# Attention step with expert routing: order of VectorE's places and gate instructions, and of POOL's scatter, changed

### What is the reference?

```python
x = x + xattn(layernorm(x), ctx, ctx, ...)        # 32 batches of 100 tokens, 361 keys, 16 heads of 16
# then, on layernorm(x):
logits = x2d @ router_w.T + router_b              # 3200 tokens, 16 experts
vals, idx = top_k(logits, 2); gates = softmax(vals)
oh = (idx.reshape(-1)[:, None] == arange(16))
pos = cumsum(oh, axis=0) - 1, taken at idx        # place of the token in its expert's queue
kept = pos < capacity                             # capacity 500
gates = where(kept, gates / (sum(gates * kept) + 1e-9), 0)
slot = idx * capacity + pos                       # the token is put there
out = x + sum over the token's two slots of gate * expert_ffn(packed)[slot]
```

### What was edited?

VectorE: the sum that gives `places` is put between the reciprocal and the product of `o_n`, ahead of the drain; the product `place_of` goes directly behind `o_n`, ahead of maximum 10 (both stood behind it). The last three gate instructions (total, inverse, share) are moved from the end of a step to the next step, behind maxima 4 and 5. POOL: the scatter, with the two small instructions that make its rows, is moved from ahead of `q_l` to behind `k_l`, and so stands directly ahead of the chain for `xn2`.

```diff
@@ POOL, step @@
+                    if st.has("project"):
+                        ... wait q_h;   q_hl[b][:, 1] = q_t - q_hl[b][:, 0]      (q_l)
+                    if st.has("prepare"):
+                        ... wait ctx_h; ctx_l[b] = ctx_in[b] - ctx_h[b]          (ctx_l)
+                    if st.has("project"):
+                        ... wait k_full1; k_l[b] = k_full - k_h[b]               (k_l)
                     if st.has("gate"):
                         b = st.buf("gate")
                         st.after("gate", "gate")
                         ...
                             nc.gpsimd.indirect_dma_start(
                                 tag_table, bass.IndirectOffsetOnAxis(ap=scatter_row[b][:, k:k + 1].bitcast(U32), axis=0),
                                 tag[b][:, k, :], None).then_inc(s_scatter[b], 16)
-                    ... the same three subtractions
                     if st.has("output"):
                         inv_std(st, "output", mv2, rstd2, "mv2")
@@ VectorE @@
-                def count(st):
+                def places_out(st):
                     if st.has("route"):
                         b = st.buf("route")
                         st.after("pf_ps", "route")
                         nc.vector.tensor_tensor(places[b][:], turn[1][0:TOK, 0:2 * EXPERTS].rearrange("p (n e) -> p n e", n=2),
                                                 places[(b - 1) % NB][:, 1:2, :].to_broadcast([TOK, 2, EXPERTS]), ALU.add).then_inc(S["places"], 1)
+                def place_chosen(st):
+                    if st.has("route"):
+                        b = st.buf("route")
                         st.after("places", "route")
                         nc.vector.tensor_tensor(place_of[b][:], chosen[b][:], places[b][:, 0:1, :].to_broadcast([TOK, 2, EXPERTS]), ALU.mult)
+                def count(st):
+                    if st.has("route"):
+                        b = st.buf("route")
                         dve.drain()
                         nc.vector.tensor_reduce(pos[b][:], place_of[b][:], AXIS_X, ALU.add).then_inc(S["pos"], 1)
@@ gate_total, gate_inverse, gate_share: stage "route" becomes "gate" (the batch of the step before) @@
@@ VectorE, step @@
                     peak(st, 4)
+                    gate_total(st)
                     peak(st, 5)
+                    gate_inverse(st)
+                    gate_share(st)
                     peak(st, 6)
...
                         nc.vector.reciprocal(inv_sum[b][:].unsqueeze(2), heads[:, :, DH:DH + 1])
+                    places_out(st)
+                    if st.has("output"):
                         dve.drain()
                         nc.vector.tensor_tensor(o_n[b][:].rearrange("p (h d) -> p h d", h=HEADS), heads[:, :, 0:DH],
                                                 inv_sum[b][:].unsqueeze(2).to_broadcast([TOK, HEADS, DH]), ALU.mult).then_inc(S["on"], 1)
+                    place_chosen(st)
                     peak(st, 10)
                     count(st)
...
                     gate_row(st)
                     gate_part(st)
                     peak(st, 15)
-                    gate_total(st)
-                    gate_inverse(st)
-                    gate_share(st)
```

More of the change, by code:

```diff
@@ L474, in step @@
                                                 ALU.add).then_inc(S["resid"], 1)
+                    if st.has("project"):
+                        b = st.buf("project")
+                        st.after("q_h", "project")
+                        nc.gpsimd.tensor_tensor(q_hl[b][:, 1], q_t[b][:], q_hl[b][:, 0].bitcast(F32), ALU.subtract).then_inc(S["q_l"], 1)
+                    if st.has("prepare"):
+                        st.after("ctx_h", "prepare")
+                        b = st.buf("prepare")
+                        nc.gpsimd.tensor_tensor(ctx_l[b][:], ctx_in[b][:], ctx_h[b][:].bitcast(F32), ALU.subtract).then_inc(S["ctx_l"], 1)
+                    if st.has("project"):
+                        b = st.buf("project")
+                        st.after(f"k_full{KD - 1}", "project")
+                        nc.gpsimd.tensor_tensor(k_l[b][:], k_full[:], k_h[b][:].bitcast(F32), ALU.subtract).then_inc(S["k_l"], 1)
                     if st.has("gate"):
@@ L486, in step @@
                                 tag[b][:, k, :], None).then_inc(s_scatter[b], 16)
[L487 to L498, removed]
                     if st.has("output"):
@@ L702, in gate_total @@
                 def gate_total(st):
-                    if st.has("route"):
-                        b = st.buf("route")
-                        st.after("part", "route")
+                    if st.has("gate"):
+                        b = st.buf("gate")
+                        st.after("part", "gate")
                         nc.vector.scalar_tensor_tensor(weight_sum[b][:], weight[b][:, 1:2], 1e-9, part_sum[b][:], ALU.add, ALU.add).then_inc(S["total"], 1)
                 def gate_inverse(st):
-                    if st.has("route"):
-                        b = st.buf("route")
-                        st.after("total", "route")
+                    if st.has("gate"):
+                        b = st.buf("gate")
+                        st.after("total", "gate")
                         nc.vector.reciprocal(weight_inv[b][:], weight_sum[b][:]).then_inc(S["inverse"], 1)
                 def gate_share(st):
-                    if st.has("route"):
-                        b = st.buf("route")
-                        st.after("inverse", "route")
+                    if st.has("gate"):
+                        b = st.buf("gate")
+                        st.after("inverse", "gate")
                         nc.vector.tensor_tensor(tag[b][:, :, 0:1], weight[b][:].unsqueeze(2),
```

### Where does the old version spend its time?

The page is one execution under the profiler, slowest core; times in us unless marked ns, Lnnn a source line. Parts: engine busy times, 40 slices in busy tenths (PEclk is TensorE's granted clock), DMA queues, the critical chain, the costliest instruction groups (busy, mean ns, idle before and its releaser), DMA issues. The chain is left out here.

```text
span 1048.5 us, 25024 instructions
## 1 busy us (share of the span) xinstructions
PE 926.0 (88%) x8740; PEld 821.0 (78%) x8740; DVE 667.8 (64%) x1695; ACT 591.9 (56%) x1317; POOL 630.7 (60%) x704
## 2 busy tenths in 40 slices
PE   2659999999999999999999824899999999999993
PEld 1658888888888888888887614788998888889993
DVE  3335778787877778787877433456655666556651
ACT  1436667767676767677675422345554555455551
POOL 4834666666676667666663234366666666666645
PEclk9989999999999999999999856999999999999997
DMA  4455656566666656575553304255565555555533
GB/s 120 117 141 133 145 133 155 132 154 131 152 135 148 141 135 152 135 153 133 138 118 78 103 13 127 69 135 126 135 157 132 129 130 136 150 141 136 130 66 40
DMA packets 120044, 131.98 MB, mean 126 GB/s; under 512 B 47634, under 2 KB 101573, under 8 KB 120002
## 3 DMA queue, kind: packets, MB, share of 16 engines
q1 hardware_dynamic: 79036, 110.89, 41.7%
q0 software_dynamic: 37312, 17.19, 10.2%
q10 hardware_dynamic: 3654, 3.34, 1.1%
HBM read 60.30 MB, written 15.37 MB: 72 GB/s over the span
## 5 line engine op out<-in xcount | busy, mean ns | idle before, releaser
L646 DVE TENSOR_REDUCE neg_max<-peak_ps 100x1 f32<-100x362 f32 x512 | 259.4, 528 | 117.5 <-PE peak_ps L850 113.5
L533 ACT ACTIVATE probs<-score_ps 120x400 f32<-120x400 f32 (+1 forms) x384 | 190.7, 508 | 91.9 <-PE score_ps L830 89.4
L850 PE MATMUL peak_ps<-k_all,q_stack 96*100 96x362 f32 x512 | 181.6, 362 | 6.5 <-DVE neg_max L646 5.2
L1239 ACT ACTIVATE hidden<-hid_ps,b_sb 128x500 f32<-128x500 f32 x128 | 86.7, 678 | 168.3 <-PE hid_ps L1178 143.5
L830 PE MATMUL score_ps<-q_stack,k_all 128*120 128x200 f32 (+1 forms) x768 | 157.2, 287 | 16.3 <-DMA q_stack<-neg_max_t 15.9
L830 PEld LDWEIGHTS score_ps<-q_stack,k_all 128*120 128x120 f32 (+1 forms) x768 | 121.5, 185 | 41.7 <-issue 30.0
L1358 POOL DMA_INDIRECT out_x<-rows_out,token x64 | 140.7, 2198 | 18.9 <-issue 18.9
L1315 DVE TENSOR_TENSOR hid_l<-hidden,hid_h 128x500 fp32r<-128x500 f32 x128 | 86.1, 673 | 36.7 <-ACT hid_h L1241 36.0
L1370 POOL DMA_INDIRECT rows_in<-token_rows,index x64 | 90.8, 1418 | 19.1 <-issue 19.1
L1194 PE MATMUL out_ps<-k_all,hid_h 128*125 128x256 f32 x512 | 94.4, 282 | 3.7 <-DVE hid_l L1315 3.6
L1194 PE MATMUL out_ps<-w,hid_h 128*125 128x256 f32 x512 | 94.5, 282 | 2.6 <-DVE hid_l L1315 2.4
(11 more groups left out here) (147 smaller groups left out, 2097.5 us busy)
## 6 DMA issues: line engine op xcount, KB each, us to landing
x_all<-in_w SPq DMA_DIRECT2D x16, 1024.0 KB, 5.1
w_raw<-in_w SPq DMA_DIRECT2D x16, 1024.0 KB, 5.1
q_stack<-q_hl SPq DMA_DIRECT2D x256, 50.0 KB, 3.4
ctx_in<-in_ctx_t SPq DMA_DIRECT2D x32, 362.0 KB, 5.9
k_all<-k_h SPq DMA_DIRECT2D x128, 90.5 KB, 3.3
k_all<-k_l SPq DMA_DIRECT2D x128, 90.5 KB, 2.4
k_all<-k_all SPq DMA_DIRECT2D x64, 181.0 KB, 2.6
q_stack<-q_stack SPq DMA_DIRECT2D x64, 100.0 KB, 2.1
```

Source lines behind the costliest of these rows:

```text
L533: nc.scalar.activation(probs[u % RING][0:n, :], score_ps[u % 2][0:n, 0:4 * TOK], ACT.Exp).then_inc(S[f"exp{u}"], 1)
L646: nc.vector.tensor_reduce(neg_max[b][:, h:h + 1], peak_bank(b, h + (h > 1))[0:TOK, 0:KEYS_EVEN], AXIS_X, ALU.max, negate=True).then_inc(S[ ...
L850: mm(peak_bank(b, h + (h > 1))[0:TOK, 0:KEYS_EVEN], q_stack[b][0:PART_ROWS, p, t, e, :], k_stack[b][0:PART_ROWS, p, t, :], start=True, sto ...
L1239: nc.scalar.activation(hidden[f % 2][:], hid_ps[f % 2][:, 0:CAPACITY], ACT.Gelu, bias=b1_sb[p][:, f:f + 1]).then_inc(T[f"gelu{f}"], 1)
```

### How fast was the old version?

| | |
|---|---|
| median of 3 runs | 1052.56 us (1049.28 to 1056.0) |
| profiled execution, its own time | 1050.44 us |
| its span | 1048.5 us |
| PE busy | 926.0 us (88%) |
| DVE (VectorE) busy | 667.8 us (64%) |
| ACT (ScalarE) busy | 591.9 us (56%) |
| POOL (GpSimd) busy | 630.7 us (60%) |

### What did the forecast say?

The prediction took the attention loop to be bound by TensorE; 25 steps x 2.0 us of waiting for xn2 gave 50 us, and 1052.6 + 50 about 1102 us, 8 times in 10 between 1084 and 1120.

### Faster or slower?

New time over old: 1.1241, so slower.

The changed kernel takes 1182.88 us (median of 4 runs, 1181.52 to 1186.17) against 1054.28 us for the kernel before, measured beside it: 1.1241 times as long, 95% interval 1.1193 to 1.1289. The direction is the one forecast, the size is not: +128.6 us where +50 was expected.

A forecast was written before the change was run, and what follows sets the result against it.

The forecast's parts named there:

- The loop: From TensorE's transposes of xn2 through k_l, scatter and xn2's chain: 18.6 to 18.8 us a step against 16.7, some 25 steps.
- 3.8 for the scatter: POOL's scatter, now between k_l and xn2's chain, was claimed to add 3.8 us to each step's loop.
- hand-over: Between POOL finishing xn2 and TensorE transposing it: claimed 0.2 to 0.36 us a step.
- The term of 2.74 us: POOL's chain of instructions making xn2, behind the moved scatter: claimed 2.74 us a step, as read before the change.
- The term of 11.9 us: From TensorE's transposes of xn2 through k_full, ctx_h and k_l to the end of k_l: claimed 11.9 us a step.
- The gain at o_n: With the places sum ahead of o_n, TensorE's transposes of o_n lose their wait for it, 0.18 us in the step shown.
- the last gate instructions cost nothing: VectorE's three last gate instructions, 0.15 to 0.17 us each, move behind maxima that were waiting for TensorE anyway.
- the gain falls into the wait for xn2: The gain at o_n was claimed to fall into TensorE's wait of about 2 us for xn2.
- The other side: On POOL, k_l ends earlier and largely hides the scatter; only 0.2 us at o_n counts, about 32 steps: 1046 us.

### Why was the prediction right in its direction and too small?

**Main cause.** In the changed kernel POOL's scatter (two indirect DMAs and the small instructions that make their rows) stands directly ahead of the chain of instructions that makes xn2, the second layer norm. That closes a loop through TensorE, which cannot go on without xn2: it now waits for xn2 in every step of the loop, 4.2 us on average, where the profile before shows no such wait. With the scatter moved and nothing else the kernel took 1191 us in one run, against 1183 us for the whole change and 1054 us before. One step grew from 16.94 to 22.22 us, by 5.28 us, and 24 to 25 such steps are the 129 us.

**The loop was foreseen, and its size at full clock nearly holds.** The prediction gave a step 18.6 to 18.8 us: 11.9 from TensorE's transposes of xn2 to the end of k_l, POOL's last subtraction, then 3.8 for the scatter, 2.74 for the chain of xn2, and a hand-over of 0.2 to 0.36. It expected 50 us in all. With semaphores in place of the three drains in that chain, and with constant matmuls that kept TensorE busy in its wait, the step was 18.10 us and the kernel 1079.7 us, 27 us above the kernel before. The chain is 2.4 us with semaphores; with drains that wait for nothing else, at 2.74, the loop is 18.4 to 18.5 us. So by itself it costs 1.2 to 1.5 us a step, not 2.0: the step before is 16.94 us on average and not the 16.7 read from one step, and the hand-over is 0.06 us.

The timelines of the whole change give each term, as means of the 20 steps from the 10th to the 30th k_l: 13.9 us from the transposes of xn2 to the end of k_l, 3.8 for the scatter, 4.5 for the chain, 0.06 for the hand-over, together 22.2. Two of them failed.

**The term of 2.74 us was mis-sized: it measures 4.5.** It was read from a step in which no indirect DMA stood directly ahead of the chain. Behind the scatter the chain's first drain, between its add and its power, lasts until the two indirect DMAs have landed: in all 26 steps in which the chain follows the scatter directly, the power began 0.21 to 0.22 us after the second landing. The gap ahead of the power was 2.0 us on average of the 20 steps, and 0.32 us before. With semaphores in place of the three drains the gap is 0.08 us and the kernel takes 1105.6 us; that run also has shorter waits and so less of the next term.

**The term of 11.9 us was mis-sized too: it measures 13.9.** It was read at full clock. After a wait of 3.5 us TensorE ran for 4 to 7 us at a granted clock of 0.58 to 0.59, mostly at 1.2 GHz; a pair of score products took 0.57 us instead of 0.36. With 30 constant matmuls in the wait, and the drains left in, the clock of the loop rose from 0.88 to 1.00, the term was 11.8 us in each of the 20 steps, and the kernel took 1161 us, 22 us less, although the filling was longer than the wait by 1.1 us. With the semaphores and no filling, both kinds of step stand side by side: the same 147 matmuls took 11.85 us at a clock of 1.00 and 13.46 us in the next step, at 0.87; filling that wait as well took the kernel from 1105.6 to 1079.7 us. So the slow rows lie on the path.

Against the step of 16.94 us, the loop at full clock with drains costs 1.5 us, the drain's wait 1.7 and the slow clock 2.0, together 5.2 of the 5.28 us. The prediction had the first and put the other two at nothing.

**The gain at o_n came alone as forecast.** The prediction gave 0.2 us a step to taking the places sum out of the way of o_n's transposes. With the places sum and place_of moved, and all else as before, the kernel took 0.9935 times as long (0.9897 to 0.9972), about 6 us, a step was 16.77 us, and TensorE's wait for the places sum was gone. In the same kernel place_of fell from 1.5 to 0.23 us; what part of the gain that has is not shown. Nor is it shown that the gain falls into the wait for xn2 in the full change, as the prediction said: the scatter's move alone, without it, took 1191 us and 22.39 us a step, but in one run.

**One step held only in the full change.** The prediction let the last gate instructions cost nothing, as they stand behind maxima that wait for TensorE. In the full change no loss by them shows. But with the scatter at its old place, VectorE's new order took 1129 us: the scatter then waits for the late gate, q_l, ctx_l and k_l run without a gap behind it, place_of, 0.18 us of work, lasts 4.1 us, and TensorE waits 2.2 us a step for the maximum behind it. With the gate early again that kernel took 1046 us. Moving the scatter removed that loss and brought a larger one.

That place_of is held by POOL's subtractions is read from three timings, and no run tests it by itself: 0.18 us at the gap between q_l and ctx_l, 1.5 us in the kernel before, from inside ctx_l to its end, and 4.1 us from inside q_l to the end of k_l. The Trainium skill's page "SBUF — State Buffer" ("Who interferes with whom") states that a VectorE instruction with two inputs in SBUF contends with a GpSimd instruction that reads SBUF, and that the one which comes second is blocked for the whole of the other; the 1.5 us agree with that. Why place_of came in behind ctx_l in the kernel before, although k_l followed without a gap, and only behind all three in the other, stays open.

**The other side did not come about.** The prediction's way to a faster kernel was that k_l ends earlier once POOL reaches q_l sooner. POOL did reach q_l sooner, and then waited 6 us for q_h (139.8 us in 23 steps). VectorE makes q_h behind maxima that wait for TensorE, so q_l follows TensorE, not POOL.

### What carries over to other kernels?

An instruction that waits for an engine's own earlier work (a drain) must be priced with what will stand ahead of it: here, behind indirect DMAs, it lasted until they had landed, 2.0 us instead of 0.32. So keep such chains clear of them, or order the chain by semaphores, which here took the kernel from 1183 to 1106 us. When a change makes TensorE wait some microseconds in each step of a loop, add what it will run at the lower clock behind each wait, here 2.0 us a step, as well as the wait; the rows read from the kernel without that wait were all at full clock (1.00 from 100 to 500 us). And undo a change in parts before calling one of them harmless: here one half hid the other's loss of some 75 us.

### What was not expected of the hardware?

- A drain on POOL took 1.3 to 3.6 us behind two indirect DMAs of 100 rows of 8 bytes each, and ended 0.2 us after the second had landed; in the same place it took 0.32 us before.
- A VectorE product of 32 elements a partition, 0.18 us alone, lasted 4.1 us beside three POOL subtractions in a row and ended with the last of them. In the kernel before it lasted 1.5 us and ended with the second of them, though the third followed without a gap.
- Waits of about 2 us were still enough to lower TensorE's clock in a part of the steps: with semaphores in place of the drains, with waits of 45.8 / 23 = 2.0 us, the granted clock of the stretch from 150 to 550 us was 0.95, and 12 of 20 steps took 13.5 us, and not 11.9, from the transposes of xn2 to the end of k_l.
